# Twenty of 32 expert pairs scatter their rows into DRAM tables by accumulating DMAs instead of one-hot products

**Profiler page.** How to read it: one execution, slowest core, us unless ns; L and a number is a source line. 1 busy time by engine, 2 the same in 40 slices (tenths; PEclk the granted TensorE clock), 3 DMA queues, 4 the chain that set the end, 5 groups by cost and what they waited for, 6 DMA issues and landing times.

```text
span 284.3 us, 4478 instructions
## 1 busy us (share of the span) xinstructions
PE 246.4 (87%) x1525; PEld 182.6 (64%) x1526; DVE 180.0 (63%) x482; ACT 116.4 (41%) x267; POOL 89.9 (32%) x80
## 2 busy tenths in 40 slices
PE   8289989986979767959889999999999999999850
PEld 3268856865577645424666777787777777777650
DVE  3699998798789986895933544444334444444284
ACT  3347678664325545514203333222333333323343
POOL 1589500592343340010057533333223330000013
PEclk9759999996999995968999999999999999999995
DMA  7950000019400022001024866566665664200004
GB/s 210 367 166 0 2 1 1 0 9 387 197 0 0 3 74 74 0 0 40 0 53 127 267 198 185 181 196 190 176 172 176 188 189 148 76 0 2 1 4 144
DMA packets 14641, 29.88 MB, mean 105 GB/s; under 512 B 2976, under 2 KB 8992, under 8 KB 14624
## 3 DMA queue, kind: packets, MB, share of 16 engines
q1 hardware_dynamic: 13088, 24.42, 26.1%
q0 software_dynamic: 1536, 5.24, 6.9%
HBM read 27.30 MB, written 2.36 MB: 104 GB/s over the span
## 4 chain that ended last, share of the span: by engine, by line
PE 58%; DVE 29%; ACT 5%; issue 4%; DMA 2%; SPq 1%; POOL 0%; DVEq 0%; ACTq 0%
PE bank L1262 22%; PE bank L1234 7%; PE bank L1252 7%; DVE cv_sb L754 4%; PE bank L1125 4%; PE bank L1114 3%; DVE st L674 3%; PE bank L1244 3%; PE bank L1223 3%; DVE sp_sb L774 2%; DVE nmr L690 1%; PE bank L1073 1%; DMA w_full<-in_w_in 1%; PE bank L1061 1%; DVE cv_sb L815 1%
## 5 line engine op out<-in xcount | busy, mean ns | idle before, releaser
L1262 PEld LDWEIGHTS bank<-y_parts,hot 128*128 128x128 f32 x480 | 58.9, 188 | 11.5 <-issue 11.2
L1262 PE MATMUL bank<-y_parts,hot 128*128 128x256 f32 x480 | 65.1, 288 | 0.0
L429 POOL DMA_INDIRECT sz_sb<-xf_rows,tok_u x32 | 36.4, 1138 | 69.0 <-DVE gate L991 48.5
L996 DVE TENSOR_SCALAR hot<-c_sb 128x1024 fp32r<-128x1024 f32 x32 | 24.2, 755 | 30.8 <-PE bank L1262 30.8
L642 ACT ACTIVATE sz_sb<-bank 128x128 f32<-128x128 f32 x32 | 8.9, 278 | 71.3 <-PE bank L1234 71.3
L981 DVE SCALAR_TENSOR_TENSOR y_parts<-bank,gate_s,y_parts 128x256 fp32r<-128x256 f32 x32 | 15.5, 484 | 29.0 <-ACT y_parts L630 29.0
L1061 PE MATMUL bank<-xT_high,w_high 128*128 128x512 f32 x56 | 23.7, 422 | 1.6 <-DVE xT_low L739 1.6
L1063 PE MATMUL bank<-xT_high,w_low 128*128 128x512 f32 x56 | 23.1, 413 | 0.0
L1062 PE MATMUL bank<-xT_low,w_high 128*128 128x512 f32 x56 | 23.0, 410 | 0.0
L754 DVE SCALAR_TENSOR_TENSOR cv_sb<-xi_sb,ch_sb,cv_sb 128x512 f32<-128x512 f32 x21 | 22.1, 1051 | 0.7
L1234 PE MATMUL bank<-ring,sz_sb 128*64 128x128 f32 x256 | 21.0, 285 | 0.0
(11 more groups left out here) (161 smaller groups left out, 452.4 us busy)
## 6 DMA issues: line engine op xcount, KB each, us to landing
ring<-in_w_exp SPq DMA_DIRECT2D x32, 512.0 KB, 3.7
w_full<-in_w_in SPq DMA_DIRECT2D x7, 256.0 KB, 5.4
x_sb<-in_x SPq DMA_DIRECT2D x4, 256.0 KB, 3.9
xf_rows<-xn_sb SPq DMA_DIRECT2D x2, 512.0 KB, 2.9
out_x<-x_sb SPq DMA_DIRECT2D x4, 256.0 KB, 2.2
wh_sb<-in_w_h2i SPq DMA_DIRECT2D x1, 512.0 KB, 6.8
wo_sb<-in_w_out SPq DMA_DIRECT2D x1, 512.0 KB, 7.6
su_sb<-in_w_su SPq DMA_DIRECT2D x1, 512.0 KB, 7.3
```

The costliest lines, as they stand in the source:

```text
L429: pool.indirect_dma_start(out=xg[:, j % RING, :], out_offset=None, in_=xf_dram, in_offset=bass.IndirectOffsetOnAxis(ap=tok_u[:, j:j + 1], ...
L996: v.tensor_scalar(hot[:, q % HOTS, :], token_no, tokf[:, bass.ds(it * RING + q, 1)], None, ALU.is_equal).then_inc(hot_ready, 1)
L1262: ins = t.matmul(total[i], hot[:, q % HOTS, P * i:P * (i + 1)], y_parts[:, q % 2, part, :], start=False, stop=False)
```

**Starting point.**

- median of 3 runs: 284.97 us (284.61 to 286.85)
- profiled execution, span: 284.3 us
- PE busy: 246.4 us, 87%
- DVE busy: 180.0 us, 63%
- POOL busy: 89.9 us, 32%
- chain that ended last: the `add` products, L1262: 22% of the span
- chain that ended last: PE in all: 58%
- bytes moved by DMA: 29.88 MB, mean 105 GB/s, best slice 387 GB/s

**Computes.**

```python
idx, wts = _router(x, gate_w, e_bias)          # 6 of 64 experts per token
shared = _relu2(x @ shared_up_w.T) @ shared_down_w.T
# _moe: T = 1024, D = 256, E = 64, CAP = 64 slots per expert
xd = jnp.zeros((E, CAP + 1, D)).at[e_flat, slot].set(x[tok])
h = _relu2(jnp.einsum('ecd,eid->eci', xd, w1))
yd = jnp.einsum('eci,edi->ecd', h, w2)
y_assign = yd[e_flat, slot] * gate
routed = jnp.zeros((T, D)).at[tok].add(y_assign)
x = x + _layernorm(shared + routed)
```

**Change tried.**

- Pairs 0 to 25, but every fourth one (3, 7, ...), are "sent", 20 in all: ACT writes their gated rows to one of four SBUF buffers (`y_sent`), and POOL issues an indirect DMA that adds these 128 rows of 1 KB to rows of a table in DRAM. `hot`, `y_low` and `add` are left out for them. The other 12 pairs, the last six among them, are added as before.
- There are two sets of tables, each of two tables of 1024 rows (one for each expert of the pair) and 128 spare rows for empty slots. Sends alternate between the sets; a send waits until the one before it on its set is done.
- The tables are zeroed near the start (4 MB of writes). When a set's last send is done, SP reads its two tables back (4 MB in all), DVE adds the four, and then adds the sum to each tile of `total` before the last normalisation.
- Weights of 19 pairs have buffers instead of 8. Eleven buffers lie over tiles that are dead after the first layer; nine of these are loaded after its last product, two after the rows are stored. Each engine's loop over pairs is unrolled.

```diff
+SENT = [j < PAIRS - TAIL and j % 4 != 3 for j in range(PAIRS)]   # TAIL = 6
+SLOTS, LATE, SETS, YS, TAB = 19, 11, 2, 4, 2 * T + P
...
+    half = p // CAP
+    for j in range(PAIRS):
+        c[:, C_DEST + j] = half * T + sent(j) % SETS * TAB
+    c[:, C_SPARE] = T + p - half * T
...
@@ sync @@
+            sp.wait_ge(zeros_ready, 1)
+            for n in range(2 * SETS):
+                row = n // 2 * TAB + n % 2 * T
+                sp.dma_start(sums_dram[row:row + T, :].rearrange("(p i) d -> p (i d)", p=P), zeros)\
+                    .then_inc(sums_zeroed, 16)
             sp.wait_ge(proj_done, 2 * NPROJ)
...
+            sp.wait_ge(mix_done, NT)
+            for j in range(RING, SLOTS - 2):
+                load_slot(sp, j)
...
+            for j in range(SLOTS, PAIRS):
+                sp.wait_ge(down_done, j - SLOTS + 1)
+                load_slot(sp, j)
+
+            for n in range(SETS):
+                sp.wait_ge(sent_done[n], 16 * ((NSENT - n + SETS - 1) // SETS))
+                for b in range(2):
+                    row = n * TAB + b * T
+                    sp.dma_start(part[2 * n + b], sums_dram[row:row + T, :].rearrange("(i p) d -> p i d", p=P))\
+                        .then_inc(part_loaded[2 * n + b], 16)
@@ gpsimd @@
+            def send(j):
+                k = sent(j)
+                pool.wait_ge(y_sent_ready, k + 1)
+                if k >= SETS:
+
+                    pool.wait_ge(sent_done[k % SETS], 16 * (k // SETS))
+                pool.indirect_dma_start(out=sums_dram, out_offset=bass.IndirectOffsetOnAxis(ap=dest_u[:, j:j + 1], axis=0),
+                                        in_=y_sent[:, k % YS, :], in_offset=None, compute_op=ALU.add)\
+                    .then_inc(sent_done[k % SETS], 16)
+
+            for j in range(RING):
+                gather(j)
+            pool.wait_ge(dest_ready, 1)
+            pool.wait_ge(sums_zeroed, 2 * SETS * 16)
+            for j in range(PAIRS):
+                if j + RING < PAIRS:
+                    gather(j + RING)
+                if SENT[j]:
+                    send(j)
@@ scalar @@
+                if SENT[j]:
+                    k = sent(j)
+                    if k >= YS:
+                        act.wait_ge(sent_done[k % SETS], 16 * ((k - YS) // SETS + 1))
+                    a.activation(y_sent[:, k % YS, :], bank[1][:, 0:D], ACT.Copy, scale=gate_s[:, j % RING:j % RING + 1])\
+                        .then_inc(y_sent_ready, 1)
...
-                normalise(xl_sb, total, g, 2 + 2 * NGR + g + 1, ln_ready)
+                normalise(xl_sb, rows(part[0]), g, 2 + 2 * NGR + g + 1, ln_ready)
@@ vector @@
+            for j in range(PAIRS):
+                if j >= 3 and not SENT[j - 3]:
+                    y_low(j - 3)
+                expert_step(j)
+            y_low(PAIRS - 3)
+            y_low(PAIRS - 2)
+            for n in range(SETS):
+                dve.wait_ge(part_loaded[2 * n], 16)
+                dve.wait_ge(part_loaded[2 * n + 1], 16)
+                add_parts(2 * n, 2 * n + 1)
+            dve.wait_ge(part_added, SETS)
+            y_low(PAIRS - 1)
+            add_parts(0, 2)
+            dve.wait_ge(part_added, SETS + 1)
+
+            def join(g):
+                dve.wait_ge(sum_done, g + 1)
+                for i in range(GT * g, GT * (g + 1)):
+                    v.tensor_tensor(part[0][:, i, :], total[i], part[0][:, i, :], ALU.add).then_inc(tot_ready, 1)
+                dve.wait_ge(tot_ready, GT * (g + 1))
+                stats(rows(part[0]), g)
@@ tensor @@
+                if j >= 1 and SENT[j - 1]:
+                    pe.wait_ge(y_sent_ready, sent(j - 1) + 1)
+                elif j >= 1:
+                    pe.wait_ge(y_low_ready, onehot(j - 1) + 1)
...
+                if 1 <= j < PAIRS + 1:
+                    turn(j - 1)
+                if j >= 2:
+                    down(j - 2)
+                if 3 <= j < PAIRS + 1 and not SENT[j - 3]:
+                    add(j - 3)
```

More of the change, by code:

```diff
@@ L36 @@
 RING = 8
+SLOTS = 19
+LATE = 11
+TAIL = 6
+SETS = 2
+YS = 4
 LN_EPS, RMS_EPS, SCALE = 1e-5, 1.1920929e-07, 2.5
@@ L39, with sent, onehot, filled @@
 ROW = D + E
+TAB = 2 * T + P
+SENT = [j < PAIRS - TAIL and j % 4 != 3 for j in range(PAIRS)]
+NSENT = sum(SENT)
+NHOT = PAIRS - NSENT
+def sent(j):
+    return sum(SENT[:j])
+def onehot(j):
+    return j - sum(SENT[:j])
+def filled(k):
+    return (k + SETS - 1) // SETS
 WARM = 19
@@ L66 @@
 C_SIDE = C_PAR + 2
-NCONST = C_SIDE + 2
+C_DEST = C_SIDE + 2
+C_SPARE = C_DEST + PAIRS
+NCONST = C_SPARE + 1
 def constants():
@@ L126, in program @@
         da_sb = sb("da_sb", [P, R, T])
+        with nc.sbuf_tensor("late_ring", [P, LATE, 2, 2 * D], F32) as late_ring:
+            pass
+        xT_low = sb("xT_low", [P, KD, T], F32R)
         w_high = sb("w_high", [P, KD, NPROJ * P], F32R)
@@ L136, in program @@
         wo_high = sb("wo_high", [P, CI, D], F32R)
+        xn_sb = sb("xn_sb", [P, NT, D])
         gw_sb = sb("gw_sb", [P, KD, E])
@@ L194, in program @@
         tokf = c_flat[:, 192:192 + PAIRS]
+        spare = c_flat[:, 256:256 + PAIRS]
+        destf = c_flat[:, 320:320 + PAIRS]
+        parts = [dt_flat, da_flat, b_flat, xT_sb[:, :, :].rearrange("p k t -> p (k t)")]
+        part = [b[:].rearrange("p (i d) -> p i d", d=D) for b in parts]
         sel_b = sb("sel_b", [P, NT, E], BF16)
@@ L201, in program, with weights @@
         y_parts = sb("y_parts", [P, 2, 2, D], F32R)
+        y_sent = sp_flat[:, 1024:1024 + YS * D].rearrange("p (s d) -> p s d", s=YS)
         gate_s = sb("gate_s", [P, RING])
         gate2 = sb("gate2", [P, RING, 2])
+        dest_u = sb("dest_u", [P, PAIRS], U32)
+        def weights(j):
+            s = j % SLOTS
+            return ring[:, s, :, :] if s < RING else late_ring[:, s - RING, :, :]
+        zeros = sz_sb[:, 0:2, :].rearrange("p c t -> p (c t)")
         bank = [ctx.enter_context(nc.psum_tensor(f"bank{n}", [P, 512], F32)) for n in range(8)]
@@ L225, in program @@
         sd_loaded = sem("sd_loaded")
-        ring_loaded = [sem(f"ring_loaded{s}") for s in range(RING)]
+        ring_loaded = [sem(f"ring_loaded{s}") for s in range(SLOTS)]
+        zeros_ready = sem("zeros_ready")
+        sums_zeroed = sem("sums_zeroed")
+        dest_ready = sem("dest_ready")
+        y_sent_ready = sem("y_sent_ready")
+        sent_done = [sem(f"sent_done{n}") for n in range(SETS)]
+        part_loaded = [sem(f"part_loaded{n}") for n in range(2 * SETS)]
+        part_added = sem("part_added")
+        tot_ready = sem("tot_ready")
         dve_link = sem("dve_link")
@@ L306, in program, with load_slot @@
         block = ctx.enter_context(nc.Block())
-        def load_slot(sp, s, j):
-            sp.dma_start(ring[:, s, :, :].rearrange("p b n -> p (b n)"), w_exp[j, :, :]).then_inc(ring_loaded[s], 16)
+        def load_slot(sp, j):
+            sp.dma_start(weights(j).rearrange("p b n -> p (b n)"), w_exp[j, :, :]).then_inc(ring_loaded[j % SLOTS], 16)
         @block.sync
@@ L336, in _ @@
+            sp.wait_ge(proj_done, 2 * NPROJ)
+            for j in range(RING):
+                load_slot(sp, j)
+            sp.wait_ge(xf_ready, HI)
+            sp.dma_start(xf_v[:, 0:HI, 0:D], xn_sb[:, 0:HI, :]).then_inc(xf_stored, 16)
+            sp.wait_ge(mix_done, NT)
+            for j in range(RING, SLOTS - 2):
+                load_slot(sp, j)
+            sp.wait_ge(xf_ready, NT)
+            sp.dma_start(xf_v[:, HI:NT, 0:D], xn_sb[:, HI:NT, :]).then_inc(xf_stored, 16)
             sp.wait_ge(gates_ready, 1)
@@ L337, in _ @@
             sp.dma_start(xf_v[:, :, D:ROW], picked).then_inc(xf_stored, 16)
[L339 to L344, removed]
+            sp.wait_ge(xfT_in_psum, 2 * KD)
@@ new lines, in _ @@
+            sp.wait_ge(xf_stored, 48)
+            for j in range(SLOTS - 2, SLOTS):
+                load_slot(sp, j)
+            for j in range(SLOTS, PAIRS):
+                sp.wait_ge(down_done, j - SLOTS + 1)
+                load_slot(sp, j)
+            for n in range(SETS):
[4 more added lines that the diff above has]
+                        .then_inc(part_loaded[2 * n + b], 16)
@@ L357, in _ @@
             g.memset(ones_b[:], 1.0).then_inc(consts_b, 1)
+            g.memset(zeros, 0.0).then_inc(zeros_ready, 1)
             pool.wait_ge(cst_loaded, 16)
@@ L423, in _, with gather @@
             pool.wait_ge(xf_stored, 48)
-            for j in range(PAIRS):
+            def gather(j):
                 if j >= RING:
@@ L571, in _ @@
                     for c in (2 * r, 2 * r + 1):
+                        if h == 0 and c == 0:
+                            act.wait_ge(sums_zeroed, 2 * SETS * 16)
                         leave(h, Z0 + c, sz_sb[:, c, s], z_ready, ACT.Silu)
@@ L623, in hidden_out, with y_out @@
                 a.activation(hT[:, q % 2, :], bank[3][:, 0:P], ACT.Copy).then_inc(hT_ready, 1)
-            def y_high(q, j):
+            def y_out(j):
                 act.wait_ge(down_done, j + 1)
```

(136 more changed lines are left out.)

13 lines of the change are left out of this document (3 added, 10 removed).

**After the run.** New time over old: 0.9313, so faster.

The kernel after takes 265.86 us (median of 4 runs, 264.27 to 266.89) where the kernel before took 285.38 us beside it: a ratio of 0.9313, with a 95% interval of 0.925 to 0.9376. The forecast was 260 us, with a range of 249 to 277.

A forecast was written before the change was run, and what follows sets the result against it. PE was taken to bound the changed stretch. 285 us less 38 us for twenty pairs without products, plus 13 us (POOL and sends 5, table wait 5, final normalisation 3), gave 260 us, range 249 to 277 us.

The forecast's parts named there:

- the prediction's sum: Whole kernel: 285 us less 38 us saved on PE plus 13 us of costs is 260 us.
- A pair without products: PE's pair loop: a pair without its 16 `add` products takes 1.85 us instead of 3.74; twenty give back about 38 us.
- Weights and zeroing: Weight loads and zeroing of the tables: they lie in idle DMA time and cost nothing.
- nearly full: POOL in the pairs: seven issues in four pairs take 8.75 us, where PE needs about 9.3 us.
- the 5 us allowed: POOL in the pairs: nearly full, and a send waiting for its forerunner costs a little; counted as 5 us.
- The wait for the tables: Before the last products: 11 us read-back and two DVE additions, mostly covered by six tail pairs; 5 us of wait.
- the tables' sum: Final normalisation, at the end: the sum of the tables costs it about 3 us.
- The way to a slower kernel: Chained sends at 9 us each: 90 us for 20, ACT stops, read-back is late, about 290 us; slower given 0.12.

**Why the prediction was right in direction and range, and 6 us short.**

The main cause of the gain is that 20 of the 32 pairs no longer pass through 16 one-hot products, 2.17 us in all, on PE, the engine that bounded them. With the sends taken out and everything else kept, the 32 pairs took 84.7 us where they took 123.4 us before: 38.7 us. The kernel with sends kept 19.3 us of that in the profile (284.3 to 265.0 us of span): 6.4 us went back in the pairs, 8.2 us in the wait before the last products, 4.5 us behind them, and 0.3 us ahead of the pairs. Against the prediction's sum the saving is 0.7 us larger, the pairs lost 1.4 us more, the wait 3.2 us more, and the end 1.5 us more.

- A pair without products was taken at 1.85 us, and 20 of them at 38 us. That was right: 123.4 less 84.7 us, over 20 pairs, is 1.93 us saved on 3.74, which leaves 1.81 us a pair.
- Weights and zeroing were taken to cost nothing. With 19 pairs resident, the loops unrolled, and nothing zeroed or sent, the kernel took 284.75 us, 0.9989 of the time before, so weights and loops by themselves neither cost nor bring anything. Zeroing alone was not run; with it the first gather started at 142.1 to 144.9 us, before at 144.6, so no cost is seen. The weight loads in the midst of sends do cost a little: without 13 of them the kernel took 262.88 us.
- POOL was costed with a gather's 1.25 us for a send too, seven issues in 8.75 us, so "nearly full". **This is the step that was wrong, and most of the miss follows from it.** A send that adds takes POOL 1.62 us and, with the pause of 0.30 us, 1.92 us from start to start. Four gathers and three sends then need 10.8 us, and the trace shows 10.90 us, while PE needs 3 × 1.81 + 3.74 = 9.2 us. POOL sets the pace. With the waits of sends that are told below, the pairs lost 6.4 us by it. That this is near the 5 us allowed is luck: the 5 us stood for a POOL that just keeps up, and with sends at a gather's price, in the kernel whose sends write in place of adding, the pairs lost nothing (84.7 us).
- The wait for the tables was taken at 5 us and cost 8.2, the largest miss of a term. It counted 11 us for reading the tables and two additions behind them. But POOL issued the last send 5.4 us after its row was ready, the send landed 3.9 us after that, and the last read came in at 243.0 us, 13 us later; the reads as a whole took from 227.5 to 243.0 us, 15.5 us for 4.2 MB. Without the reads and the additions behind them the kernel took 255.91 us; with the sends gone and the reads kept, 250.55 us.
- The end was allowed 3 us for the tables' sum and cost 4.5. DVE's eight additions into the last sum make up 2.3, the third addition of the tables, which stands ahead of them, 0.9, and 1.2 lie behind the last store in every kernel that sends rows and in none that does not; for these the cause stays open.
- That the addition is what loads POOL is shown by sends that write their rows in place of adding them: 988 ns instead of 1616 for a send, PE without a pause from 157 to 228 us, 254.13 us. By pairs and wait that is 6.4 + 3.7 = 10.1 us of what was given back. In the other direction, one more POOL instruction ahead of each send, 0.46 us more a send, made the kernel 7 us slower, 272.81 us.
- The way to a slower kernel, sends of 9 us each that hold one another up, came only in a small part. They landed 4.4 us after their issue at the median. But one that was issued amid the weight loads landed 8.39 us later, and the next of its set was issued 0.77 us behind that landing; four others, the last send among them, followed their forerunner's landing by the same 0.77 us. In all POOL stood 2.4 us for this, and ACT 1.7 us for a buffer. With 13 weight loads left out POOL's 2.4 us were 0.1, and the pairs took 2.3 us less.

The chained sends are as the Trainium skill asks in "DMA: Bandwidth & Descriptors", under "Rules for kernel authors": an accumulating DMA reads its destination and writes it later, so another access of the same bytes has to wait for its semaphore. No run here left that wait out. The same page of the Trainium skill, under "Anatomy of one DMA — SWDGE (gpsimd) path", calls the cost of making descriptors "small, variable". If POOL's time on a send is that making, which no run here shows, this trace does not agree for a send that adds: 1616 against 988 ns, twenty times, is 12.6 us on the engine that set the pace.

Left open: why an addition needs 144 packets where a write needs 48, and whether POOL's longer time comes from them. No run changed the size or the number of rows.

**What to carry to other kernels.**

Moving work from the busiest engine to another makes the other's issue time the next thing to count: cost each new DMA by a row of its own kind, since an accumulating scatter took POOL 1.6 times as long as a plain one. Where a result comes back at the end through memory, add up the lag of the last issue, its landing, the read and the additions behind it: here they took 25.5 us from the last row to be sent (220.57 us) to the last products (246.09), and the pairs that were left covered only 15.5 of them. Where DMAs wait for one another, look at their longest landing under load, here 8.39 us beside a median of 4.4, and not at the median alone. Run one kernel with the new part alone left out: it tells at once which of the two, the saving or the costs, was mis-sized.

**What the runs showed of the hardware.**

- An indirect DMA of 128 rows of 1 KB that adds took POOL 1616 ns, one that writes 988 ns, a gather of 128 rows of 1.25 KB 988 ns. The adding one put three times the packets on its queue, 144 to 48, for the same bytes.
- After the wait of 9.39 us, in which PE did nothing, its granted clock was down: a mean of 0.62 in the 8 us before the last products and 0.66 while they ran. The 32 products took 5.83 us, where they took 4.03 us behind a wait of 1.19 us. Between the level of 2.4 GHz (1.00) and that of 1.2 GHz (0.50) these means lie near the lower. It cost little here, at most the 0.9 us by which the end is longer than in the kernel that has no reads (18.9 and 18.0 us), since DVE was in the third addition of tables for the first 2.05 us of these products and paced the end after it.

```profile
238.00:246.00 8.00, 0.00 (x0) 0.00 (x0) 4.43 (x4) 0.52 (x1) 0.00 (x0) 0.62 0.43 148
246.00:252.00 6.00, 5.83 (x32) 5.66 (x32) 5.73 (x14) 0.20 (x1) 0.00 (x0) 0.66 0.00 0
```

These are the two stretches of the kernel after, in the columns of the views of stretches above; the last three numbers are the granted clock, the DMA share and GB/s.

- Amid the pairs the clock fell once too, behind a shorter stand of PE: after 1.67 us without work 16 products of `add` took 3.62 us, where the others take 2.15 to 2.17 us. The mean granted clock was 0.86 from 200 to 212 us, and 1.00 from 157 to 190 us. Without the 13 weight loads it stayed at 1.00 in the pairs, so a part of the 2.3 us that they gained there may be this; no run parts it from the waits of sends.

```profile
203.75 0.44 PE L1338 MATMUL bank<-cst,sz_sb 128*128 128x128 f32 x2 [1.67 <-DMA sz_sb<-xf_rows,tok_u]
...
205.55 3.62 PE L1378 MATMUL bank<-y_parts,hot 128*128 128x256 f32 x16
```
